# A symmetric Gram matrix computed in quadrants on the two halves of TensorE, with the index picks on GpSimd and ScalarE

### What does this kernel compute?

```python
# x: (16, 128, 128, 128) float32, tokens are its 16384 pixels per image
def conv(x, w):                       # on LayerNorm over channels of x
    xf = x.reshape(B, C, N)
    gram = einsum('bcn,bdn->bcd', xf, xf) / N
    y = einsum('bcd,bdn->bcn', gram, xf)
    return einsum('oc,bcn->bon', w, y)

def ffn(t):                           # on LayerNorm over channels of the tokens
    logits = einsum('bsd,ed->bse', t, gate_w) + gate_b          # E = 64 experts
    topv, topi = top_k(softmax(logits, axis=1), K=8)            # 8 tokens per expert
    pooled = einsum('bked,bke->bed', t[topi], topv)             # one row per expert
    out = gelu([pooled, 1] @ weight1) ... @ weight2
    return scatter_add(zeros, topi, out * topv)

x = x + conv(ln(x));  t = tokens(x);  t = t + ffn(ln(t));  return image(t)
```

### What was edited?

The Gram matrix is symmetric. For even tiles the kernel now computes its upper 64 rows in full and the lower right quadrant; for odd tiles the lower 64 rows in full and the upper left quadrant. The first products of a pair use 64 columns of weights and stream 128 columns, the second stream 64; output rows 0 to 63 and 64 to 127 belong to opposite halves of the array. The off-diagonal quadrants then hold half of the tiles each. So at the border TensorE transposes the copied matrix, ScalarE copies the two off-diagonal quadrants of the transpose into `gramT`, and two more products add it. One product with a zero row opens each accumulation. For the first 14 images the picks leave VectorE: GpSimd compares and multiplies, ScalarE sums, one pick in each of the steps 23 to 30, and `choose_rows` and `choose_weights` move from steps 25 and 26 to 31 and 32. GpSimd also adds the eight weighted blocks of rows to two before `pool_rows`, which then has two products instead of eight.

```diff
 RP = 20
 FIRST = -AHEAD
 PICK = 18
+PICKED = 23
+ROWS = 31
 FETCH = 33
 TAKEN = 41
 TURN = 48
...
         wk = sb("wk", [128, 3, 24])
         vv = sb("vv", [128, 3, 24])
         tg = sb("tg", [128, K])
-        grow = sb("grow", [128, 1])
+        grow = sb("grow", [128, 2])
+        gramT = sb("gramT", [128, 128])
         wt = sb("wt", [128, 1])
         convN = sb("convN", [128, 128])
         lnv = sb("lnv", [128, 24])
...
 
             return (t - offset) // NG if t >= offset and (t - offset) % NG == 0 and (t - offset) // NG < B else None
 
+        def part_at(b, n):
+
+            if b >= B - 2 or n < 3:
+                return b * NG + PICK + n
+            return b * NG + ROWS + n - 7 if n >= 7 else None
+
+        def pick_at(b, k):
+
+            return b * NG + PICKED + k if b < B - 2 else None
+
         def chain_width(t):
             return 24 if is_gather_chain(t) else 16
 
...
                         load_w((238, 242, 246, 250, 255).index(t))
                     sp.wait_ge(x2T_ready, 2 * t + 2)
                     store_tok(t)
-                b = at(t, PICK + 8)
-                if b is not None and b < B - 1:
-                    sp.wait_ge(rows_ready, b + 1)
-                    sp.dma_start(rowd[b], R_all[:, b, :]).then_inc(rows_stored, 16)
+                for b in range(B - 1):
+                    if t == part_at(b, 8):
+                        sp.wait_ge(rows_ready, b + 1)
+                        sp.dma_start(rowd[b], R_all[:, b, :]).then_inc(rows_stored, 16)
                 for b in range(B):
                     if t == taken_at(b) and b < B - 1:
                         keep_rows(b)
...
                 pool.wait_ge(rows_kept, 16 * (b + 1))
                 for k in range(2 * part, 2 * part + 2):
                     ins = pool.tensor_scalar(G[:, k, :], G[:, k, :], rw[:, k:k + 1], 1.0, ALU.mult, ALU.mult)
+                settle(ins)
+                if part >= 2:
+                    q = 2 * part - 4
+                    ins = pool.tensor_tensor(G[:, q:q + 2, :], G[:, q:q + 2, :], G[:, q + 4:q + 6, :], ALU.add)
+                    settle(ins)
                 if part == 3:
-                    ins.then_inc(u_ready, 1)
+                    pool.tensor_tensor(G[:, 0:2, :], G[:, 0:2, :], G[:, 2:4, :], ALU.add).then_inc(u_ready, 1)
+
+            def pick_one(b, k):
+                pool.wait_ge(table_ready, b + 1)
+                pool.wait_ge(pick_taken, pos0(b * K + k))
+                settle(pool.tensor_scalar(junk[:, :], iota[:, :], posf[:, k:k + 1], 1.0, ALU.is_equal, ALU.mult))
+                pool.tensor_tensor(junk[:, :], junk[:, :], rtab[:, :], ALU.mult).then_inc(pick_ready, 1)
 
             for t in range(FIRST + 2, LAST + 1):
                 if has_chain(t - 1):
...
                     for k in range(K):
                         if t == fetched_at(b, k):
                             gather(b, k)
+                        if t == pick_at(b, k):
+                            pick_one(b, k)
 
             def scatter_patch(b, k):
                 if k == 0:
...
                     norm_z(t + GRAM, 1, (0, 1, 2, 3))
                 if not border and has_chain(t - 1):
                     seed(t - 1)
+                if border:
+                    act.wait_ge(gt_done, t // NG + 1)
+                    act.activation(gramT[0:E, E:128], GM[0:E, 384 + E:512], ACT.Copy, accum_out=grow[0:E, 1:2]).then_inc(gt_copied, 1)
+                    act.activation(gramT[E:128, 0:E], GM[E:128, 384:384 + E], ACT.Copy, accum_out=grow[E:128, 1:2]).then_inc(gt_copied, 1)
                 if has_after(a):
                     copy_x2(a, 0)
                 if border:
...
                     softmax_part(t - 3)
                 if 0 <= t + GRAM + 1 < NCH:
                     norm_z(t + GRAM + 1, 0, (0, 1, 2, 3))
+                for b in range(B):
+                    for k in range(K):
+                        if t - 1 == pick_at(b, k):
+                            act.wait_ge(pick_ready, b * K + k + 1)
+                            act.activation(junk[:, :], junk[:, :], ACT.Copy, accum_out=R_all[:, b, k:k + 1]).then_inc(pick_taken, 1)
                 b = at(t, PICK + 2)
                 if b is not None:
                     act.wait_ge(shift_ready, b + 1)
...
                 dve.tensor_scalar(ia[:, :], cidx[:, par, :], T - 1, 6, ALU.bitwise_and, ALU.logical_shift_left)
                 settle(dve.tensor_scalar(cidx[:, par, :], cidx[:, par, :], 7, None, ALU.logical_shift_right))
                 settle(dve.tensor_tensor(rtab[:, :], ia[:, :], base[:, :, :].rearrange("p k a -> p (k a)"), ALU.add))
-                settle(dve.tensor_tensor(rtab[:, :], rtab[:, :], cidx[:, par, :], ALU.add))
+                dve.tensor_tensor(rtab[:, :], rtab[:, :], cidx[:, par, :], ALU.add).then_inc(table_ready, 1)
+                dve.wait_ge(table_ready, b + 1)
 
             def pick(b, k0):
                 for k in range(k0, k0 + 2):
...
                     dve.tensor_copy(RU_all[:, b, k0:k0 + 2], R_all[:, b, k0:k0 + 2]).then_inc(rows_ready, 1)
 
             def choose_rows(b):
+                if b < B - 2:
+                    dve.wait_ge(pick_taken, K * (b + 1))
                 if b < B - 1:
                     dve.tensor_copy(RU_all[:, b, :], R_all[:, b, :]).then_inc(rows_ready, 1)
                 dve.wait_ge(e16_ready, b + 1)
...
                     ins.then_inc(st_ready, 1)
                 parts = (choose_top, choose_shift, choose_table, lambda b: pick(b, 0), lambda b: pick(b, 2),
                          lambda b: pick(b, 4), lambda b: pick(b, 6), choose_rows, choose_weights)
-                for n, part in enumerate(parts):
-                    b = at(t, PICK + n)
-                    if b is not None:
-                        part(b)
+                for b in range(B):
+                    for n, part in enumerate(parts):
+                        if t == part_at(b, n):
+                            part(b)
                 for b in range(B):
                     if t == taken_at(b) + 2:
                         weigh_means(b)
...
                 if v % NG == 0 and h == 0 and v:
                     pe.wait_ge(bt_copied, v // NG)
                     pe.wait_ge(pooled_ready, pos0(v // NG - 3))
+                if v % NG == 0 and h == 0:
+                    pe.matmul(GM[:, 0:128], pooled[:, E, 0:1].to_broadcast([128, 128]), ident[:, :], start=True, stop=False)
                 for i in range(4 * h, 4 * h + 4):
-                    z = zT[:, v % 2, i, :]
-                    ins = pe.matmul(GM[:, 0:128], z, z, start=(v % NG == 0 and i == 0), stop=(v % NG == NG - 1 and i == 7))
+                    z, last = zT[:, v % 2, i, :], v % NG == NG - 1 and i == 7
+                    if i % 2 == 0:
+                        pe.matmul(GM[0:E, 0:128], z[:, 0:E], z, start=False, stop=False)
+                        ins = pe.matmul(GM[E:128, E:128], z[:, E:128], z[:, E:128], start=False, stop=False)
+                    else:
+                        pe.matmul(GM[E:128, 0:128], z[:, E:128], z, start=False, stop=last)
+                        ins = pe.matmul(GM[0:E, 0:E], z[:, 0:E], z[:, 0:E], start=False, stop=last)
                 if h == 1:
                     ins.then_inc(gram_done, 1)
 
...
                 pe.wait_ge(pooled_ready, b)
                 pe.wait_ge(u_ready, b + 1)
                 pe.wait_ge(wt_ready, b + 1)
-                for k in range(K):
+                for k in range(2):
                     pe.matmul(GM[:, 256:256 + E], G[:, k, :], fold[:, :], start=(k == 0), stop=False)
                 ins = pe.matmul(GM[:, 256:256 + E], wt[:, 0:1].to_broadcast([128, 128]), fold[:, :], start=False, stop=True)
                 ins.then_inc(pool_rows_done, 1)
 
+            def turn_gram(i):
+                pe.wait_ge(gram_copied, i + 1)
+                pe.transpose(GM[:, 384:512], gram[:, :], ident[:, :]).then_inc(gt_done, 1)
+
             def matrix(i):
-                pe.wait_ge(gram_copied, i + 1)
+                pe.wait_ge(gt_copied, 2 * i + 2)
                 pe.matmul(GM[:, 128:256], gram[:, :], convT[:, :], start=True, stop=False)
-                pe.matmul(GM[:, 128:256], grow[:, 0:1].to_broadcast([128, 128]), convN[:, :], start=False, stop=True
+                pe.matmul(GM[:, 128:256], gramT[:, :], convT[:, :], start=False, stop=False)
+                pe.matmul(GM[:, 128:256], grow[:, 0:1].to_broadcast([128, 128]), convN[:, :], start=False, stop=False)
+                pe.matmul(GM[:, 128:256], grow[:, 1:2].to_broadcast([128, 128]), convN[:, :], start=False, stop=True
                           ).then_inc(bt_done, 1)
 
             for t in range(FIRST, LAST + 1):
...
                     conv(t, 1)
                 if has_after(t - 3):
                     logits(t - 3)
+                if late and has_after(t):
+                    turn_gram(t // NG)
                 if has_after(a):
                     x2_back(a, 0)
+                if u < NCH:
```

(15 more changed lines are left out.)

### What does the profiler show before the change?

One profiled execution on the slowest core, in us unless ns is written; L12 is line 12 of the kernel. 1 busy time (PEld: TensorE's weight loads), 2 busy tenths in 40 slices (PEclk: granted clock), 3 DMA queues, 4 the chain that ended last, 5 costly groups with the idle time before them and its releaser, 6 DMA issues.

```text
span 2698.7 us, 53906 instructions
## 1 busy us (share of the span) xinstructions
PE 2160.4 (80%) x16934; PEld 1840.4 (68%) x16934; DVE 2095.9 (78%) x6290; ACT 1625.4 (60%) x4712; POOL 1400.5 (52%) x4144
## 2 busy tenths in 40 slices
PE   8999999999999999999999999864625544544455
PEld 7888888878888788887887878643325434543444
DVE  6999999999999999999999999974515534553432
ACT  7888887888888888888888888532302212221221
POOL 3666767667676676766767667775021112111210
PEclk9999999999999999999999999986767767776777
DMA  4544545544455455444455445446769999999999
GB/s 169 177 157 157 165 159 163 162 160 157 160 162 162 160 157 163 161 161 160 159 165 161 157 160 162 163 151 208 270 231 409 412 404 404 404 405 405 392 404 407
DMA packets 212012, 614.15 MB, mean 228 GB/s; under 512 B 18704, under 2 KB 21072, under 8 KB 178832
## 3 DMA queue, kind: packets, MB, share of 16 engines
q1 hardware_dynamic: 186128, 459.68, 48.0%
q10 hardware_dynamic: 17408, 134.22, 12.1%
q0 software_dynamic: 8192, 16.79, 2.8%
HBM read 324.31 MB, written 286.33 MB: 226 GB/s over the span
## 4 chain that ended last, share of the span: by engine, by line
DVE 35%; PE 26%; DMA 21%; POOL 7%; issue 5%; ACT 4%; SPq 1%; DVEq 0%; POOLq 0%; ACTq 0%
DVE Y L647 10%; DMA Y<-row_scratch 8%; DVE st L654 7%; PE bank L888 6%; DVE st L639 6%; DMA out_dram<-Y 6%; PE bank L919 6%; DMA tok_scratch<-Y,RU_all 5%; DVE cidx L671 4%; PE bank L927 4%; PE bank L896 3%; DVE cand L669 3%; POOL F L418 3%; PE bank L904 3%; ACT F L514 2%
## 5 line engine op out<-in xcount | busy, mean ns | idle before, releaser
L418 POOL TENSOR_SCALAR F<-Y,pr 128x128 f32<-128x128 f32 x2048 | 722.7, 373 | 26.6 <-POOL pr L411 0.3
L514 ACT ACTIVATE F<-Y,pr 128x128 f32<-128x128 f32 x1984 | 608.2, 393 | 4.4 <-POOL pr L411 4.4
L647 DVE SCALAR_TENSOR_TENSOR Y<-bank,pr,Y 128x128 f32<-128x128 f32 x2048 | 571.2, 342 | 44.8 <-PE bank L888 31.8
L888 PE MATMUL bank<-BT,X 128*128 128x128 f32 x4096 | 531.3, 279 | 61.2 <-DVE Y L647 61.2
L1039 PE MATMUL bank<-ident,X 128*128 128x128 f32 x2048 | 299.2, 317 | 330.2 <-DVE Y L869 121.5
L888 PEld LDWEIGHTS bank<-BT,X 128*128 128x128 f32 x4096 | 488.9, 193 | 82.7 <-DVE Y L647 82.2
L1039 PEld LDWEIGHTS bank<-ident,X 128*128 128x128 f32 x2048 | 283.7, 167 | 345.9 <-DVE Y L869 125.0
L919 PE MATMUL bank<-F 128*128 128x128 f32 x4096 | 501.7, 276 | 1.1 <-ACT F L514 0.9
L606 ACT ACTIVATE Y<-bank 128x512 f32<-128x512 f32 x256 | 142.3, 599 | 596.6 <-PE bank L1039 379.4
L919 PEld LDWEIGHTS bank<-F 128*128 128x128 f32 x4096 | 477.4, 192 | 6.5 <-ACT F L514 3.8
L654 DVE BATCH_NORM_STATS2 st<-Y 128x6 f32<-128x256 f32 x1024 | 388.3, 421 | 9.9
(11 more groups left out here) (129 smaller groups left out, 1960.3 us busy)
## 6 DMA issues: line engine op xcount, KB each, us to landing
X<-in_x_dram SPq DMA_DIRECT2D x256, 512.0 KB, 4.2
tok_scratch<-Y SPq DMA_DIRECT2D x256, 512.0 KB, 2.8
X<-tok_scratch SPq DMA_DIRECT2D x64, 2048.0 KB, 17.9
out_dram<-Y ACTq DMA_DIRECT2D x64, 2048.0 KB, 14.7
X<-in_L_ffn_weight_dram SPq DMA_DIRECT2D x20, 1024.0 KB, 8.7
kept_scratch<-G SPq DMA_DIRECT2D x16, 512.0 KB, 4.0
Y<-in_L_ffn_weight_dram SPq DMA_DIRECT2D x8, 1024.0 KB, 11.7
Y<-kept_scratch SPq DMA_DIRECT2D x10, 512.0 KB, 28.1
```

Of the source, the lines that this page charges most:

```text
L418: ins = pool.tensor_scalar(z2[:, (2 * a + h) % 3, i % 4, :], Y[:, a % RY, i, :], pr[:, a % RP, 8 + i:9 + i], 1.0, ALU.mult, ALU.mult)
L514: ins = act.activation(zT[:, w % 2, 4 * h + i, :], Y[:, w % RY, 4 * h + i, :], ACT.Copy, scale=pr[:, t % RP, 4 * h + i:4 * h + i + 1])
L647: ins = dve.scalar_tensor_tensor(tile, bank[h][:, (i % 4) * 128:(i % 4 + 1) * 128], pr[:, (a - 18) % RP, i:i + 1], tile, ALU.mult, ALU.add)
L888: ins = pe.matmul(bank[h][:, i * 128:(i + 1) * 128], X[:, a % RX, h, i * 128:(i + 1) * 128], BT[:, :], start=True, stop=True)
```

### What were the times without the change?

| | |
|---|---|
| time, median of 3 runs | 2698.66 us (2697.73 to 2699.65) |
| the profiled execution's own time | 2700.55 us |
| its span | 2698.7 us |
| busy share of the span: TensorE / VectorE / ScalarE / GpSimd | 80% / 78% / 60% / 52% |
| 600 to 1000 us, busy of every 100 us: TensorE / VectorE / ScalarE / GpSimd | 96.2 to 97.7 / 95.8 to 96.0 / 80.7 to 82.2 / 68.8 to 70.9 |
| granted TensorE clock in these 400 us | 1.00 |
| pick on VectorE, one instruction and its accumulator read | 344 ns and 83 ns |
| GpSimd, TENSOR_SCALAR 128x128 | 373 ns |

### What happened to the run time?

The edit cost 2.1% of the run time.

| | before | after |
|---|---|---|
| time, median | 2699.15 us (2697.73 to 2702.21) | 2757.44 us (2752.34 to 2760.93) |
| ratio | | 1.0213, 95% interval 1.0194 to 1.0232 |
| span of the profiled execution | 2698.7 us | 2759.1 us |
| one image in the streaming stage, from BT copy to BT copy, most images | 112.2 us | 116.3 us |
| Gram of one chunk on TensorE | 1.79 us | 1.49 us |

The change is slower by 58 us. All of it lies in the streaming stage, where an image takes about 4 us longer. (The BT copy is ScalarE's copy of the convolution's matrix, once at every border; BT is the name of the copied tile.) First the page after: engines, TensorE's clock and the chain that ended last.

The account below looks back on a forecast made before the run. In the streaming stage, two thirds of the span, TensorE and VectorE were taken to alternate in setting a chunk's pace; net savings of 2.5 to 3 us an image, 14 to 16 times, 35 to 48 us, gave 2657 us, likely 2615 to 2725.

Parts of the forecast that it names:

- idle time for the picks: Streaming stage: GpSimd and ScalarE have idle time to take the picks that leave VectorE in fourteen images.
- their handshake: Exchange between GpSimd and ScalarE for the moved picks: may cost some tenths of a microsecond.
- The relief of VectorE: Fourteen images lose their picks on VectorE: four chunks each fall from 7.04 to about 6.48 us, 2.2 us an image.
- The Gram: Gram of one chunk on TensorE: 1.75 us instead of 1.79, hardly any gain, as weight loads double to 32.
- The strongest way to slower: 64-column halves do not overlap: Gram 2.69 us a chunk, TensorE sets every chunk, about 2830 us; half the overlap lost, about 2720.
- The border: At the border a transpose, two more products and two ScalarE copies in a row add an estimated 1 us on TensorE's path.
- Folding the pooling: Pooling at the border keeps 4 of 16 passes, 1.73 to about 0.4 us, a saving of 1.3.

### Why was the prediction wrong?

The forecast was 2657 us, faster by 42; it is 2757 us, slower by 58.

**The failing step: GpSimd was taken to have idle time for the picks.** What stood on record for this was its busy share, about 70% in the streaming stage; the picks got no price there, and their handshake was put at some tenths of a microsecond. But GpSimd stands in a loop with VectorE and ScalarE (statistics, variance, seed, root, scaling) that each chunk goes round in order, and the picks came into chunks in which it also gathers or weighs. The last two of an image's four weighing chunks had half a microsecond of idle time in them; a pick takes 1.2 us and its waits, two additions another 1.5. These chunks grew from about 6.3 us to 8.0 and 8.74, against the 6.35 to 6.48 us that VectorE and TensorE need. **This is the main cause of the outcome.** With the picks put back on VectorE and everything else left, the kernel takes 2710.8 us instead of 2757.4; with only GpSimd's two instructions of a pick added to that, on data that nobody reads, 2772.0 us. Beside the picks the additions, with what they save in the pooling, are 12 us of the loss (2745.7 us without them); beside picks on VectorE they gained 7.

**The only price on record for such work was that of another operation.** The page before has a 128x128 TENSOR_SCALAR on GpSimd at 373 ns, but that row multiplies. The comparison of a pick takes 725 ns, and the product behind it 457 (26 picks of the changed kernel):

```profile
L474 POOL TENSOR_SCALAR junk<-iota,posf 128x128 f32<-128x128 f32 x26 | 18.9, 725 | 3.4 <-ACT junk L604 2.3
...
L475 POOL TENSOR_TENSOR junk<-junk,rtab 128x128 f32<-128x128 f32 x26 | 11.9, 457 | 2.2
```

**The relief of VectorE was right in direction and a third to a half as large.** Forecast were 2.2 us for each of 14 images, 31 us. If GpSimd is kept busy with a pick's two instructions either way, the kernel that really moves the picks is 10 us better than the one that keeps them on VectorE with the old Gram and border (2715.5 against 2725.4 us), and about 17 us with the quadrants and the folded pooling. Both figures are net of what the exchange of the picks costs.

**The Gram was mis-sized, and its size did not matter.** The forecast let the weight loads bind and counted 1.75 us a chunk; it is 1.49. The loads of the two halves go on beside the products, and a pair of tiles comes down to its 192 streamed columns per half, 0.34 us. The Trainium skill says so on its page "TensorEngine Tiling (Array Packing)", section "Key Properties": tiles operate independently, and different ones can load weights and multiply in parallel. The trace agrees, with starts 0.01 us apart. The strongest way to slower that was named, halves that do not overlap, did not come about. Yet with the quadrants alone and the border of before, which leaves half of the off-diagonal sums out of the Gram matrix, the kernel took 2696.2 us against 2698.8. The forecast had TensorE set the pace of a chunk without picks by 0.13 us (6.48 against 6.35). But over an image VectorE is busy 96% of the time either way; in the same 500 us TensorE's waits for VectorE's residual additions rose from 15.5 to 19.6 us, so a part of what TensorE gains is seen again as waiting.

**The border was named and too cheap.** It was put at 1 us an image, on TensorE, and to be paid by 1.3 us saved in the pooling. The Gram copy, the transpose, two copies on ScalarE and four products follow one another, with the chunk's transposes between them: from the start of the Gram copy to the start of the copy of the convolution's matrix it takes 2.79 us with the quadrants alone instead of 1.16 us before, 1.6 us more. The quadrants with this border and the old pooling cost 1.4 us an image and 19 us in all (2717.5 us), and nothing with the border of before. Folding the pooling came out nearly as forecast, at 1.1 us an image, but moved the end by only 7 us (2710.8).

**What was not foreseen at all: a slower clock at the border.** Quadrants and picks cost 19 and 17 us apart, and 47 together where the pooling stays as before (2745.7 us). With both, the last pick is summed by ScalarE right ahead of the Gram copy, TensorE waits, and in 12 of 15 images its clock then falls to half. From the Gram copy to the copy of the convolution's matrix it then takes 3.97 us instead of 2.79, while the rest of an image takes 112.1 us, as with the picks alone. These 1.2 us in 12 images, about 14 us, are enough for the 11 us that the sum of 19 and 17 lacks; no run changed the clock by itself. In the changed kernel the clock falls at two borders only, 1.4 us each, so most of its 58 us is not the clock.

### What carries over to other kernels?

An engine's mean busy share does not show the room in a particular step: before moving work, read the idle time in the very chunks where it will land, behind the instructions it will share them with, and look up the price of the same operation, not of the same instruction kind. Of two engines at 96%, shortening the work of one gave next to nothing here, as the other stayed full. A symmetric matrix that is put together at a serial border costs latency there, whatever it saves elsewhere.

### What did the runs show of the hardware?

- Opposite halves of TensorE overlapped almost fully even in these short products: 32 weight loads and 32 passes of 64 and 128 columns took 1.49 us, against 1.79 us for 16 whole passes of 128 columns. One after the other the 32 passes would take about 2.69 us, an estimate from 0.112 us for 128 columns.
- A TENSOR_SCALAR on GpSimd that compares (is_equal) and multiplies took 725 ns for 128x128 in the changed kernel, where one of the same shape that multiplies twice took 377 ns.
- TensorE's granted clock was 0.83 over 730 to 740 us in the kernel with quadrants, picks on GpSimd and the old pooling, with its four transposes and products there at 1.2 GHz, twice as long as at 2.4 GHz. Ahead of it stood waits: TensorE waited 2.32 us for ScalarE before the logits and 1.02 us for the Gram copy, and was busy 6.66 of these 10 us. In the changed kernel with the picks back on VectorE it was busy 8.69 us of 720 to 730 at its border and kept 1.00. The Trainium skill's page "TensorE: Matmul & The Clock Gate", section "What's actually happening", says that "the default state is throttled, and activity releases the throttle"; the trace agrees in that the clock fell after these waits and was full again for the convolution behind the border, whose 16 passes took 1.79 us.
- A border at the lower clock took 4.1 instead of 2.79 us from the Gram copy to the copy of the convolution's matrix, and its image 117.7 instead of 116.3 us, in the changed kernel.
